# A modulation buffer of its own for the last batch, another order on GpSimd, and sorted tiles without a loop, in a transformer block with routed experts

## The edit

Batch 7 gets its own buffer for the four modulation rows, `modbc_last`, loaded early in the attention of batch 7 (with `load_shared`). The old load of batch 7's modulation leaves the ending, and the gate rows of batch 6 (`load_gb_rows(B - 2)`) are loaded within batch 7. On GpSimd the scatter of batch 6 goes ahead of the first three foldings, and the power of batch 7's second norm ahead of the last five. All loops over sorted tiles become straight code on all five engines, with constants in place of registers in their waits and places.

```diff
--- before.py
+++ after.py
@@ -158,6 +158,7 @@
         h2T = later_view(5)
         gb_all = later_view(6, 2).rearrange("p (b c) -> p b c", b=B)
         modbc = later_view(8).rearrange("p (m c) -> p m c", m=4)
+        modbc_last = sb("modbc_last", [P, 4, C])
         wmod_bc = later_view(8)
 
         mods = later[0:B, 0:5 * C].rearrange("p (m c) -> p m c", m=5)
@@ -354,6 +355,7 @@
         inverse_ready = sem("inverse_ready")
         mods_stored = sem("mods_stored")
         modbc_loaded = sem("modbc_loaded")
+        mod_last_loaded = sem("mod_last_loaded")
         gb_loaded = sem("gb_loaded")
         wproj_ready = sem("wproj_ready")
         xr_ready = sem("xr_ready")
@@ -488,6 +490,8 @@
                     sp.dma_start(h2T_of[5], h2T_d[5 * P:6 * P, :]).then_inc(h2T_loaded, 16)
                 sp.wait_ge(scores_ready, (b * 16 + 8) * 3)
                 features(b, 3)
+                if not prep:
+                    load_gb_rows(b - 1)
                 if prep:
                     store_terms(b + 1, 0)
                     store_terms(b + 1, 1)
@@ -506,6 +510,8 @@
                 for k, src in enumerate((w_gate_d[0:P, :], w_gate_d[P:F, :], w_up_d[0:P, :], w_up_d[P:F, :])):
                     sp.dma_start(raw_up[:, k, :], src).then_inc(shared_loaded, 16)
                 sp.dma_start(raw_down, w_down_d.rearrange("c (k n) -> c k n", k=2)).then_inc(shared_loaded, 16)
+                sp.dma_start(modbc_last[:, :, :].rearrange("p m c -> p (m c)"),
+                             mod_d[B - 1:B, 0:4 * C].to_broadcast([P, 4 * C])).then_inc(mod_last_loaded, 16)
 
             def load_turned():
 
@@ -581,8 +587,6 @@
             x1_v = x1_d.rearrange("(t p) c -> p t c", p=P)
             sp.wait_ge(av_done, 4 * B - 1 + 2)
             sp.dma_start(x_last, x_d[B - 1, :, :].rearrange("(i p) c -> p i c", p=P)).then_inc(xr_loaded, 16)
-            load_gb_rows(B - 2)
-            load_modulation(B - 1)
             sp.wait_ge(x1_stored, 16 * (B - 1))
             sp.wait_ge(scores_free, 3 + 3 * 16 * B)
             for e in range(HALF // 2):
@@ -596,15 +600,9 @@
 
             sp.wait_ge(table_ready, 1)
             sp.wait_ge(scattered, PADS + B * NQ * 16)
-            for k in range(RING):
-                load_sorted(k, k)
-            with sp.Fori(1, TILES // RING) as n:
-                for k in range(RING):
-                    sp.wait_ge(row_sent[k], n * 16)
-                    sp.sem_inc(sp_waits_passed, 1)
-                    load_sorted(n * RING + k, k)
-            for t in range(TILES // RING * RING, TILES):
-                sp.wait_ge(row_sent[t % RING], t // RING * 16)
+            for t in range(TILES):
+                if t >= RING:
+                    sp.wait_ge(row_sent[t % RING], t // RING * 16)
                 load_sorted(t, t % RING)
 
             for k in range(RING):
@@ -704,10 +702,10 @@
                 pool.wait_ge(modbc_loaded, b * 16 + 16)
                 pool.tensor_tensor(Wproj_b[:, :], Wproj[:, :], modbc[:, 0, :], ALU.mult).then_inc(wproj_ready, 1)
 
-            def shift_residual(b, rows_in=xr):
+            def shift_residual(b):
 
                 pool.wait_ge(xr_loaded, b * 16 + 16)
-                pool.tensor_tensor(rows_in[:, :, :], rows_in[:, :, :], modbc[:, 1:2, :].to_broadcast([P, NQ, C]), ALU.add)\
+                pool.tensor_tensor(xr[:, :, :], xr[:, :, :], modbc[:, 1:2, :].to_broadcast([P, NQ, C]), ALU.add)\
                     .then_inc(xr_ready, 1)
 
             def scatter(b):
@@ -800,31 +798,30 @@
             with pool.Fori(2, B - 1) as b:
                 batch(b, True, True, True)
             batch(B - 1, True, False, True)
-            scale_proj(B - 1)
-            shift_residual(B - 1, x_last)
+            pool.wait_ge(mod_last_loaded, 16)
+            pool.tensor_tensor(Wproj_b[:, :], Wproj[:, :], modbc_last[:, 0, :], ALU.mult).then_inc(wproj_ready, 1)
+            pool.wait_ge(xr_loaded, B * 16)
+            pool.tensor_tensor(x_last, x_last, modbc_last[:, 1:2, :].to_broadcast([P, NQ, C]), ALU.add)\
+                .then_inc(xr_ready, 1)
+            scatter(B - 2)
             pool.wait_ge(gb_loaded, 16)
             pool.wait_ge(misc_used, first_job(B - 1) + jobs(True, False, True).index("wdn") + 1)
             pool.wait_ge(turned_ready, 6 + 3 * 16 * B)
             fold_gb(range(3))
-            scatter(B - 2)
+            power(B - 1, var_eps2, rstd2, var2_ready, rstd2_ready)
             fold_gb(range(3, B))
-            power(B - 1, var_eps2, rstd2, var2_ready, rstd2_ready)
             pool.wait_ge(top_ready, B)
             pool.tensor_tensor(score[:, :], inverse_e[:, :], top[:, :], ALU.pow).then_inc(score_exp, 1)
             scatter(B - 1)
 
             def send(t, k):
                 pool.wait_ge(out_copied, t + 1)
-                pool.sem_inc(pool_waits_passed, 1)
                 pool.indirect_dma_start(routed_d,
                                         bass.IndirectOffsetOnAxis(ap=row_in[:, k, C:C + 1].bitcast(i32), axis=0),
                                         row_out[:, k % DEEP, :], None, bounds_check=B * T - 1,
                                         oob_is_err=False).then_inc(row_sent[k], 16)
 
-            with pool.Fori(0, TILES // RING) as n:
-                for k in range(RING):
-                    send(n * RING + k, k)
-            for t in range(TILES // RING * RING, TILES):
+            for t in range(TILES):
                 send(t, t % RING)
 
 
@@ -1010,21 +1007,14 @@
                 act.wait_ge(actT_ready, t + 1)
                 act.activation(act_hT[:, k % 2, :], turned_bank[1][:, 0:F], ACT.Copy).then_inc(actT_copied, 1)
 
-            def twelve(n):
-
-                for k in range(RING):
-                    t = n * RING + k
-                    if not isinstance(n, int) or t + 2 < TILES:
-                        gate(t + 2, k + 2)
-                    if not isinstance(n, int) or t + 1 < TILES:
-                        copy_actT(t + 1, k + 1)
-
             gate(0, 0)
             gate(1, 1)
             copy_actT(0, 0)
-            with act.Fori(0, TILES // RING) as n:
-                twelve(n)
-            twelve(TILES // RING)
+            for t in range(TILES):
+                if t + 2 < TILES:
+                    gate(t + 2, t + 2)
+                if t + 1 < TILES:
+                    copy_actT(t + 1, t + 1)
 
 
         @block.vector
@@ -1375,8 +1365,8 @@
             norm2_stats(B - 1)
             sh_mult(1, 1)
             chain(normalize(B - 1, xr, x1, mv2, rstd2, rstd2_ready))
-            chain(V.tensor_tensor(xr[:, :, :], xr[:, :, :], bc4(modbc[:, 2, :]), ALU.mult))
-            V.tensor_tensor(xr[:, :, :], xr[:, :, :], bc4(modbc[:, 3, :]), ALU.add).then_inc(h2_ready, 1)
+            chain(V.tensor_tensor(xr[:, :, :], xr[:, :, :], bc4(modbc_last[:, 2, :]), ALU.mult))
+            V.tensor_tensor(xr[:, :, :], xr[:, :, :], bc4(modbc_last[:, 3, :]), ALU.add).then_inc(h2_ready, 1)
             sh_mult(2, 0)
             sh_mult(2, 1)
             sh_add(0)
@@ -1407,26 +1397,12 @@
                 V.tensor_tensor(act_h[:, k % 3, :], gated[:, k % 2, :], score_bank[k % 3][:, F:2 * F], ALU.mult)\
                  .then_inc(act_ready, 1)
 
-            def out_sorted(t, k, n):
+            def out_sorted(t, k):
                 dve.wait_ge(down_ready, t + 1)
-                if k >= DEEP:
-                    dve.wait_ge(row_sent[k - DEEP], n * 16 + 16)
-                elif not (isinstance(n, int) and n == 0):
-                    dve.wait_ge(row_sent[k - DEEP + RING], n * 16)
+                if t >= DEEP:
+                    dve.wait_ge(row_sent[(t - DEEP) % RING], (t - DEEP) // RING * 16 + 16)
                 V.tensor_tensor(row_out[:, k % DEEP, :], [y_bank, misc][k % 2][:, 0:C], row_in[:, k, C + 1:ROW], ALU.mult)\
                  .then_inc(out_copied, 1)
-
-            def twelve(n):
-
-                for k in range(RING):
-                    t = n * RING + k
-                    if isinstance(n, int) and t >= TILES:
-                        break
-                    if not isinstance(n, int) or t + 3 < TILES:
-                        row_t(t + 3, k + 3)
-                    if not isinstance(n, int) or t + 2 < TILES:
-                        gate_up(t + 2, k + 2)
-                    out_sorted(t, k, n)
 
             row_t(0, 0)
             row_t(1, 1)
@@ -1434,10 +1410,12 @@
             row_t(2, 2)
             gate_up(0, 0)
             gate_up(1, 1)
-            twelve(0)
-            with dve.Fori(1, TILES // RING) as n:
-                twelve(n)
-            twelve(TILES // RING)
+            for t in range(TILES):
+                if t + 3 < TILES:
+                    row_t(t + 3, t + 3)
+                if t + 2 < TILES:
+                    gate_up(t + 2, t + 2)
+                out_sorted(t, t % RING)
             for b in range(B):
                 r = slice(b * NQ, b * NQ + NQ)
                 dve.wait_ge(routed_loaded[b], 16)
@@ -1743,9 +1721,10 @@
```

(45 more changed lines are left out.)

## What the kernel has to compute

```python
x = L0_attn_x                                   # (8, 512, 128)
mod = (_silu(L0_c) @ L0_wmod).reshape(L0_c.shape[0], 6, 1, -1)
sa, ca, ga, sb, cb, gb = (mod[:, 0], mod[:, 1], mod[:, 2], mod[:, 3], mod[:, 4], mod[:, 5])
ga = (2 * (ga >= 0) - 1) * jnp.maximum(jnp.abs(ga), 0.25)
gb = (2 * (gb >= 0) - 1) * jnp.maximum(jnp.abs(gb), 0.25)
h = _layernorm(x, axis=-1) * (1 + ca) + sa
x = x + ga * _L0_attn_ref(h, ...)               # causal bias from fire_bias, softmax, y @ Wproj + bproj
h = _layernorm(x, axis=-1) * (1 + cb) + sb
x = x + gb * _L0_ffn_ref(h, ...)

# _L0_ffn_ref, on x of shape (tokens, 128)
logits = x @ w_router.T                         # 16 experts, TOP_K = 1
_, top_idx = jax.lax.top_k(logits, TOP_K)
scores = jax.nn.sigmoid(logits) * mask
masked_inputs = scores.T[:, :, None] * x[None, :, :]
gate_up = jnp.einsum('eth,ehf->etf', masked_inputs, gate_up_proj)
gate, up = jnp.split(gate_up, 2, axis=-1)
expert_out = jnp.einsum('etf,efh->eth', up * jax.nn.silu(gate), down_proj)
shared = jax.nn.silu(x @ w_gate.T) * (x @ w_up.T) @ w_down.T
out = shared + expert_out.sum(axis=0)
```

## Baseline

| | before |
|---|---|
| median of three runs | 667.34 us |
| profiled execution | 669.39 us, span 667.6 us |
| TensorE matmul busy | 586.9 us (88%) |
| VectorE busy | 435.0 us (65%) |
| ScalarE busy | 395.2 us (59%) |
| GpSimd busy | 275.4 us (41%) |
| mean granted clock of TensorE | 0.959 |

### One profiled run, no edit

One profiled execution on the slowest core, in us unless ns is written; L12 is line 12 of the kernel. 1 busy time (PEld: TensorE's weight loads), 2 busy tenths in 40 slices (PEclk: granted clock), 3 DMA queues, 4 the chain that ended last, 5 costly groups with the idle time before them and its releaser, 6 DMA issues.

```text
span 667.6 us, 17149 instructions
## 1 busy us (share of the span) xinstructions
PE 586.9 (88%) x5165; PEld 383.7 (57%) x5166; DVE 435.0 (65%) x1829; ACT 395.2 (59%) x781; POOL 275.4 (41%) x350
## 2 busy tenths in 40 slices
PE   2975358999999999999999999999999699999970
PEld 0322135666666667676667676667665456666650
DVE  6889237676778768668668668667675364554543
ACT  5986025776767777677677778677674122444430
POOL 5466300730760740650660660660343320555550
PEclk9989759999999999999999999999999799999995
DMA  2598931541553533533533433534718752233308
GB/s 53 111 202 209 222 105 51 168 164 65 179 153 114 171 127 104 171 125 110 171 115 115 165 123 118 153 121 137 221 52 216 228 184 79 83 102 100 105 17 251
DMA packets 75484, 91.16 MB, mean 137 GB/s; under 512 B 10495, under 2 KB 59393, under 8 KB 75436
## 3 DMA queue, kind: packets, MB, share of 16 engines
q1 hardware_dynamic: 71628, 82.14, 42.6%
q0 software_dynamic: 3808, 8.43, 3.6%
HBM read 53.26 MB, written 27.77 MB: 121 GB/s over the span
## 4 chain that ended last, share of the span: by engine, by line
PE 67%; DVE 9%; issue 7%; DMA 6%; POOL 5%; SPq 2%; ACT 1%; DVEq 0%; POOLq 0%
PE turned_bank L1506 21%; PE y_bank L1523 10%; PE score_bank L1490 8%; PE score_bank L1760 6%; PE turned_bank L1509 5%; DMA xt<-in_L_attn_x_dram 2%; DMA bias<-biased 2%; PE misc L1470 2%; PE turned_bank L1697 2%; DVE probs L1283 2%; PE misc L1458 2%; DVE biased L1294 2%; PE turned_bank L1767 1%; POOL routed_out L819 1%; PE misc L1777 1%
## 5 line engine op out<-in xcount | busy, mean ns | idle before, releaser
L1142 DVE CUSTOM_DVE_ANT_0 biased<-score_bank,bias 128x512 f32<-128x512 f32 (+3 forms) x512 | 227.8, 486 | 93.0 <-PE score_bank L1490 56.7
L848 ACT ACTIVATE probs<-turned_bank 128x512 f32<-128x512 f32 (+1 forms) x384 | 182.5, 525 | 95.4 <-PE turned_bank L1506 95.4
L1506 PE MATMUL turned_bank<-ident,biased 128*128 128x128 f32 x1280 | 219.5, 284 | 0.2 <-ACT biased L855 0.2
L1506 PEld LDWEIGHTS turned_bank<-ident,biased 128*128 128x128 f32 x1280 | 156.9, 141 | 32.4 <-issue 19.9
L1509 PE MATMUL turned_bank<-neg_ident,rowmax 128*128 128x128 bf16 x768 | 151.1, 220 | 0.0
L855 ACT ACTIVATE biased<-biased,neg_max 128x512 f32<-128x512 f32 x128 | 92.5, 723 | 24.3 <-DVE neg_max L1150 24.2
L1490 PE MATMUL score_bank<-kf,qf 48*128 48x512 bf16 (+3 forms) x512 | 72.2, 305 | 23.6 <-DMA kf<-feature_terms 17.1
L1509 PEld LDWEIGHTS turned_bank<-neg_ident,rowmax 128*128 128x128 bf16 x768 | 85.1, 111 | 0.0
L1523 PE MATMUL y_bank<-probs,vaug 128*32 128x512 f32 (+3 forms) x1024 | 82.0, 438 | 0.2 <-ACT probs L848 0.2
L1490 PEld LDWEIGHTS score_bank<-kf,qf 48*128 48x128 bf16 x512 | 27.9, 94 | 79.1 <-issue 33.4
L819 POOL DMA_INDIRECT routed_out<-biased,bias x47 | 45.9, 978 | 58.7 <-issue 29.5
(11 more groups left out here) (224 smaller groups left out, 827.6 us busy)
## 6 DMA issues: line engine op xcount, KB each, us to landing
qf<-feature_terms SPq DMA_DIRECT2D x64, 192.0 KB
kf<-feature_terms SPq DMA_DIRECT2D x64, 192.0 KB
bias<-biased SPq DMA_DIRECT2D x10, 640.0 KB, 6.4
feature_terms<-parts SPq DMA_DIRECT2D x16, 384.0 KB, 4.2
bias<-sorted_rows SPq DMA_DIRECT2D x47, 128.5 KB, 2.1
feature_terms<-parts SPq DMA_DIRECT2D x16, 256.0 KB, 4.4
bias<-_L_ffn_gate_up_proj_dram SPq DMA_DIRECT2D x16, 256.0 KB, 5.5
bias<-later SPq DMA_DIRECT2D x6, 640.0 KB, 5.6
```

The costliest lines, as they stand in the source:

```text
L848: act.activation(probs[:, c0:c0 + n], turned_bank[k][:, 0:n], ACT.Exp).then_inc(turned_free, 1)
L1142: last = V.tensor_tensor_reduce(out=biased[:, s, OFF[i]:OFF[i] + n], in0=score_bank[k][:, c0:c0 + n], in1=bias_v[:, head_of(h), OFF[i]:OFF ...
L1506: last = mm(dst, biased[:, s, OFF[i] + j * P:OFF[i] + j * P + P], ident[:, :], is_transpose=True, start=True, stop=(i == NQ - 1))
```

## On the chip

The edit saved 1.5% of the run time.

| | before | after |
|---|---|---|
| median of four runs | 666.96 us (664.94 to 668.42) | 657.15 us (656.63 to 659.73) |
| ratio | | 0.985, 95% interval 0.9822 to 0.9878 |
| span of the profiled execution | 667.6 us | 658.0 us |
| TensorE matmul busy | 586.9 us | 582.7 us |
| VectorE busy | 435.0 us | 437.7 us |

A forecast was written before the change was run, and what follows sets the result against it. Bound by one dependent path: last batch's norm, router, ranks, tile table, then TensorE. 667.3 less 10.9 (pause 6.45, clock 4.4) less 2.3 (written-out tiles) gave 654.1; predicted 654.5 us, range 651.5 to 658.5.

The forecast's parts named there:

- The power runs as soon as the variance is there: Second norm of batch 7, GpSimd: power ahead of five foldings runs at about 515.4 us, some 6.9 us sooner.
- This removes the pause of 6.45 us: TensorE in the ending: turning of the rows follows its earlier work at once, removing 6.45 us idle.
- The clock stays up, worth 4.4 us: TensorE behind the pause: no fall to 0.60 of its clock for 11 us, saving 4.4 us; otherwise 658.5 us.
- Written-out tiles save 2.3 us: Sorted tiles: gaps at loop turns, 0.74 and 1.04 us, and about 0.5 at the last part's entry vanish: 2.3 us.
- The way to a slower kernel (679 us): Sorted tiles: longer code costs each of 24 looped tiles about 1.04 us, 25 against 13 gained; slower by over 0.3%: 0.03.
- The allowance for a delay of VectorE by the earlier scatter or the rows' load (656 us): Ending: residual rows' load or earlier scatter delays VectorE somewhat, giving 656 us; no chance of its own.

## Afterwards

### Why the prediction came out 2.65 us low, and what brought the gain

**The main cause is the last batch's own modulation buffer, not the new order on GpSimd.** With the shared buffer, GpSimd sat idle for 16.60 us, until the load of the modulation had landed and it could start at 510.06 us, and then had 12.2 us of work (the projection's weights, an add, eight foldings, a scatter) ahead of the power of the second norm. With a buffer of its own, filled long before, it adds to the residual rows as soon as these have landed: 3.92 us ahead of the ending's first shared product (503.63 against 507.55 us), where the add came 5.08 us behind that product before (510.48 against 505.40), so 9.0 us sooner. A kernel with the buffer, the earlier gate rows and the written-out tiles, but with GpSimd's old order, took 656.56 us against 657.15 for the whole change; from the ending's first shared product to the last down product it needed 45.29 us, the whole change 47.04, the kernel before 56.10. (The earlier load of the gate rows was in every run that had the buffer, so its share is not shown; the wait that the trace names is the one for the modulation.) The new place of the power alone, in the kernel before, shortened the way to the turning of the rows by only 1.25 us, and the time from 667.33 to 665.86.

**The forecast** was 654.5 us, with a range of 651.5 to 658.5; the time measured fell from 666.96 to 657.15. Direction and place of both gains were right: in the profiles the ending gave 9.06 us (10.9 were forecast) and the sorted tiles 3.04 (2.3 were forecast), 12.10 together; 2.50 us went the other way in the stretches outside, 1.61 of them in code that is the same in both kernels, which leaves 9.60. That the total came near is in part luck: the tiles gave 0.74 us more than forecast and hid part of what the ending fell short by.

- **"The power runs as soon as the variance is there": right.** It started 0.07 us after the variance operation had ended. The reason given first, its place ahead of the foldings, was not what mattered: with the buffer kept and the power behind all eight foldings it started 0.56 us after that operation, and TensorE's pause was 0.50 us. With both old orders on GpSimd and the buffer it started 0.08 us after it, and there was no pause.
- **"This removes the pause of 6.45 us": the step that failed.** 1.67 us of it remained. The forecast's sum carried VectorE's normalizing at the duration it had while GpSimd was at rest, 1.11 us for four operations. Putting the power first makes GpSimd do its five foldings beside exactly these operations, and they took 2.81 us, the multiply behind them 1.11 in place of 0.69. With the foldings held back until the rows were done, the four took 1.11 us again, the pause was nil, the ending fell from 47.04 to 45.14 us, and the time was 655.35 us beside 657.15 (the ratios to the kernel before, 0.9824 and 0.985, have intervals that overlap; the ending's stretches do not leave it open). So the foldings that the new order put beside the normalizing cost 1.9 us.
- **"The clock stays up, worth 4.4 us": right, 4.29 us in the profiles.** From the rows' turning to the last down product the kernel went from 35.53 to 31.24 us, with a granted clock of 1.00 throughout. All kernels with a pause of at most 1.67 us kept it; those with pauses of 5.20 to 6.45 us fell to 0.50, which is 1.2 GHz. The Trainium skill ("TensorE: Matmul & The Clock Gate", Part 1) states these two levels, and that an idle engine falls to the lower; the traces agree. What the fall costs is less sure than the sum had it: two further profiles of kernels in which the clock fell, at pauses of 5.20 and 6.29 us, needed 33.13 and 33.73 us, so 1.9 and 2.5 us more than at full clock. That the estimate met the profile so closely is luck. A smaller toll in the usual run of the kernel before would explain why the medians differ by 9.8 us where ending and tiles together gave 12.1 in the profiles; that is argued, not shown.
- **"Written-out tiles save 2.3 us": right in kind, too small.** Alone they took the tiles from 87.93 to 84.90 us and the time from 667.33 to 664.76. The sum counted the gaps of TensorE at the loops' turns (0.74, 1.04 and 0.47 us, together 2.25) and left out that the products behind each gap took 1.12 us in the chain where those of other tiles take 0.93, three times 0.19 or 0.57 us. Both make 2.82 us of the 3.04. The tile's pace of 1.70 us stayed, and the longer straight code cost TensorE nothing that shows. (The tiles that were already written out behind the loops are eleven, not twelve as the forecast has it; nothing hangs on it.)
- **The way to a slower kernel (679 us)** had each tile of the former loops pay about a loop's turn for the longer code. It did not come: the tiles took 84.89 us, fewer than before. One send on GpSimd came 0.32 us late (1.04 us of idle time ahead of it where 0.72 is usual), and nothing waited for it.
- **The allowance for a delay of VectorE by the earlier scatter or the rows' load (656 us)** named the right engine, but what delayed the norm was the foldings: with the early scatter and the load kept and only the foldings held back, VectorE's norm ran undisturbed. GpSimd's add to the rows, now sooner, did delay VectorE's one-hot rows of batch 6 (0.99 us in place of 0.23) ahead of the ending; putting that add behind them gave 0.23 us again, and the stretch to the ending stayed at 71.6 us.

### What to carry to other kernels

When an engine's late result has a whole list ahead of it, look first at what the list itself waited for: starting the list earlier made the order in it unimportant. Before background work is moved behind a critical step on another engine, ask what will then run beside it; VectorE's four float32 normalizing operations on data in SBUF took two and a half times as long beside GpSimd's multiplies, and one added wait gave 1.9 us of the ending back. And compare kernels by stretches between marks that both have, since time in unchanged code scattered by 2.8 us here, more than most of these effects.

### What the runs showed of the hardware that was not expected

GpSimd's work slows VectorE, it seems by whole instructions. A normalizing operation of 128x128 elements took 762 ns beside foldings and 343 ns alone. GpSimd lost nothing by it: the five foldings had a median of 713 ns beside these operations and of 719 ns in the kernel before, where they ran ahead of them. Very short operations suffer the most for their length: the one-hot rows (128x64) took 0.99 us in place of 0.23 beside an add of 1.26 us, and an add of 128x4 elements 0.63 us in place of 0.17 beside foldings. VectorE's operations that read PSUM and one tensor in SBUF did not suffer: the projection's add took 0.69 us with and without foldings beside it. Nor did the four operations of the norm's statistics, which read one tensor in SBUF: 0.87 us with foldings beside them and without.

A load of 2 KB of modulation to all 128 partitions (256 KB) landed late for its size. In the kernel before it landed after 9.9 us, the gate rows beside it after 9.8, and an ordinary load of 256 KB issued just ahead of them after 3.4 (issues from 495 to 515 us, size and median us to landing):

```profile
bias<-_L_ffn_gate_up_proj_dram SPq DMA_DIRECT2D x5, 256.0 KB, 8.1
...
probs<-in_L_attn_x_dram SPq DMA_DIRECT2D x1, 256.0 KB, 3.4
rows<-modulation SPq DMA_DIRECT2D x1, 256.0 KB, 9.8
later<-modulation SPq DMA_DIRECT2D x1, 256.0 KB, 9.9
```

The first line is the expert weights' loads, issued behind the two. The first of them took 9.2 us and the second 8.1, where in the changed kernel, with no such load just ahead, the first two took 2.8 and 3.3 us. So the two modulation loads were slow and what stood behind them was held up too; what makes them slow was not tried. Issued at 457 us in the changed kernel, amid other loads, the same 256 KB landed after 6.7 us. In the kernel before this landing was the wait at the head of GpSimd's list.
